# A decoder layer on eight cores: output projection in plain fp32, one activation table set, query norm from a logarithm, new instruction orders

## The chip, the cores and the metric

One Trainium2 chip, eight cores on two dies. Each core computes two of the sixteen batch elements and needs nothing from the others. The metric is device time in microseconds of the slowest core; the profile is that of the slowest core of one execution.

## What is computed

The reference is one post-norm decoder layer. Shapes per core: two batches of 256 rows by 256 columns.

```python
# L0_attn: 16 heads of 64, window 128 with one window back, rotary
qkv = x @ W_qkv
...
attn = jax.nn.softmax(sim, axis=-1)
out = jnp.einsum('bhwij,bhwjd->bhwid', attn, bv)
...
return out @ W_out
# L0_xattn: one head of 256 over the context
...
# L0_ffn: 16 heads of 16 with normed queries, gates over the heads
q_norm = q / jnp.linalg.norm(q, axis=-1, keepdims=True)
q_scaled = (q_norm + query_embedding[None]) * jax.nn.softplus(temperature)[None]
attn = jnp.einsum('bhqd,bhkd->bhqk', q_scaled, k) / math.sqrt(hd)
...
x = _layernorm(x + _L0_attn_ref(x, L0_attn_W_qkv, L0_attn_W_out), axis=-1)
x = _layernorm(x + _L0_xattn_ref(x, ctx_1024, ctx_1024, ...), axis=-1)
x = _layernorm(x + _L0_ffn_ref(x, ...), axis=-1)
```

## The kernel before

The kernel is one program of five instruction streams, one for each engine: TensorE, VectorE, ScalarE, GpSimd (POOL) and SyncE (SP), which issues every transfer. The order of the steps on each engine is written out by hand in `ORDER`, one list for each engine. A step is name:batch:index. Semaphores join the engines; a step stands still until what it waits for is there, and everything behind it on its engine with it. PSUM is a ring of seven banks that the steps take in TensorE's order, and an eighth bank, `y_bank`, that sums the output projection.

The steps of a batch. `unit` computes a 256-column piece of q or k, or half of v, as three products of split fp32r halves (high x high, high x low, low x high); `split` makes the halves of the weights, the high one on ScalarE, the low one on VectorE. For q and k VectorE rotates and POOL adds, and `pack` moves the result. `scores`, `mask` (VectorE), `exp` (ScalarE), `norm` (reciprocal on VectorE, scaling on POOL), `turn` (transpose on TensorE, copy on ScalarE) and `values` are the windowed attention, two heads a step. `values` leaves a pair of heads in a bank: ScalarE copies it as `o_high` (L970), VectorE takes the difference as `o_low` (L1160), and `y` (L714) multiplies both with `wout_high` and `wout_low`, six fp32r products of 128x128 by 256 columns for each pair of heads, eight pairs a batch. `split_out` makes these two parts of the output weights, in two halves (L930 on ScalarE, L1155 on VectorE), from the staged weights in `m_probs`.

`z1` adds the projection to x and takes the moments, `x1T` to `cross_values` are the cross attention (`fold`, `fold_bias`, `g`, `brow`, `xv` prepare it), `z2` ends it. `fq`, `fk`, `fv` are the projections of the third part. The query norm then is: a square on ScalarE, a reduction on VectorE, a first guess from the bit pattern (L1384), three Newton steps of three small instructions, a product with the scale of the head (L1399), the product with the queries (L1404) and the addition of the scaled embedding (L1406). `fqT` and `fkT` transpose, ScalarE takes the high part (L903), VectorE the low part (L1121), POOL copies the high part again (`again_q`, `again_k`), and SP stacks the parts, four transfers each of q and k for a batch (`stack_q`, `stack_k`, L439). `m_scores`, `m_max` (VectorE, L1241), `m_turn` (whose row SP puts into the stack, L503), `m_again`, `m_exp` (L1061), `m_values` and `m_back` are the third attention; `gate`, `factor`, `ffn`, `sum3`, `norm3` the end.

`soft` computes softplus of the temperatures: an exponential and a logarithm on ScalarE (L935), 13 small steps on VectorE and the scaling of the embedding (L1196); its input comes with `vectors`, loaded after the first `pack`. `warm` and `warm_again` are products of a constant tile into `y_bank`, two a step, that nobody reads.

## Time and profile before

| | |
|---|---|
| time, median of 3 runs | 188.56 us (186.78 to 191.74) |
| profiled execution, its own time | 189.75 us |
| its span (slowest core, core 5) | 187.9 us |
| spans of the eight cores | 182.4 to 187.9 us |

The profile counts from the first instruction. PE is TensorE's products, PEld its weight loads, DVE VectorE, ACT ScalarE, POOL GpSimd, SPq the issues of transfers by SyncE. L714 is line 714 of the kernel. A product of fp32 operands that are not fp32r stands in the profile as two instructions. Matmuls overlap, so the durations of single ones add up to more than the time from one to the next; the chain and the starts give the latter. PE's idle time of a merged row is that before its first instruction.

### The profile page before, as it was taken

What the parts mean: (1) busy time and instruction counts of PE and PEld (TensorE: products, weight loads), DVE (VectorE), ACT (ScalarE), POOL (GpSimd) and SP (SyncE); (2) the same over time, 40 slices, a digit from 0 to 9 for tenths busy, and PEclk for the clock granted to TensorE, in tenths of its full rate; (3) what the DMA queues carried; (4) which work ended last, traced back from release to release, by engine and by line L of the source; (5) the groups of instructions that cost most, each with busy time, mean ns of one, the idle gap of its engine ahead of it and who ended that gap; (6) DMA issues with size and microseconds to landing.
All of it is one profiled execution on the core that took longest, in us unless ns stands there. A gap on an engine that the chain in (4) does not pass through costs nothing.

```text
span 187.9 us, 3976 instructions; the slowest of 8 cores (182.4 to 187.9 us)
## 1 busy us (share of the span) xinstructions
PE 171.7 (91%) x1292; PEld 130.4 (69%) x1292; DVE 131.8 (70%) x424; ACT 102.5 (55%) x289; POOL 64.9 (35%) x110
## 2 busy tenths in 40 slices
PE   2679899996999999699999999999998858999999
PEld 0559788883979897598888997776775334565653
DVE  0477897959986522594989884899888782837571
ACT  4237368870999268919468864333465251885100
POOL 2023779686327501246744914300306100000210
PEclk9999999999999699999999999999999996999999
DMA  5898766568930400013160003950005882000101
GB/s 130 262 293 239 223 170 171 171 142 234 233 125 0 112 3 0 3 46 69 56 147 21 5 0 68 198 130 1 4 5 107 167 178 54 2 4 0 59 0 56
DMA packets 13204, 18.28 MB, mean 97 GB/s; under 512 B 1088, under 2 KB 8320, under 8 KB 13184
## 3 DMA queue, kind: packets, MB, share of 16 engines
q1 hardware_dynamic: 13184, 18.03, 38.3%
q8 instruction: 11, 0.18, 0.4%
q14 instruction: 9, 0.07, 0.1%
HBM read 9.08 MB, written 0.52 MB: 51 GB/s over the span
## 4 chain that ended last, share of the span: by engine, by line
PE 63%; DMA 14%; ACT 7%; DVE 6%; issue 4%; SPq 3%; POOL 2%; ACTq 0%; DVEq 0%
PE y_bank L624 7%; PE y_bank L714 6%; PE bank L653 5%; PE bank L663 5%; PE bank L686 4%; DMA qk_t<-qk_rot 4%; PE bank L601 4%; DMA v<-in_w_qkv 4%; PE bank L864 4%; PE bank L592 4%; DMA wqkv_high<-wqkv_low 3%; PE bank L698 3%; PE bank L675 2%; PE bank L584 2%; ACT m_probs L1061 2%
## 5 line engine op out<-in xcount | busy, mean ns | idle before, releaser
L540 POOL TENSOR_SCALAR probs<-probs,row_inv 128x128 f32<-128x128 f32 x64 | 27.5, 449 | 39.8 <-DVE row_inv L1232 39.7
L951 ACT ACTIVATE probs<-scores,neg_max 128x128 f32<-128x128 f32 x64 | 28.4, 453 | 3.7 <-DVE neg_max L1223 3.6
L532 POOL TENSOR_TENSOR qk_rot<-qk_rot,rope_sin 128x512 f32<-128x512 f32 x16 | 22.1, 1388 | 17.1 <-DVE rope_sin L1211 17.0
L1241 DVE TENSOR_REDUCE m_max<-bank 128x2 f32<-128x512 f32 x32 | 20.3, 684 | 6.4 <-PE bank L832 6.2
L1223 DVE CUSTOM_DVE_ANT_0 scores<-bank,mask_s 128x128 f32<-128x128 f32 x64 | 19.3, 351 | 4.9 <-ACT probs L951 3.9
L1061 ACT ACTIVATE m_probs<-bank 128x512 f32<-128x512 f32 x32 | 16.8, 604 | 5.4 <-PE bank L850 4.2
L653 PE MATMUL bank<-x_t_high,wqkv_high 128*128 128x256 f32 x64 | 14.0, 301 | 6.0 <-DVE wqkv_low L1150 4.2
L516 POOL TENSOR_SCALAR var_eps<-moments 128x2 f32<-128x2 f32 x6 | 1.7, 279 | 51.4 <-DVE moments L1100 51.3
L624 PE MATMUL y_bank<-warm_tile 128*128 128x512 bf16 x72 | 18.1, 386 | 1.0 <-POOL warm_tile L522 1.0
L963 ACT ACTIVATE probs_t<-bank 128x384 f32<-128x384 f32 x32 | 13.8, 491 | 4.8 <-PE bank L686 3.9
L653 PEld LDWEIGHTS bank<-x_t_high,wqkv_high 128*128 128x128 f32 x64 | 10.4, 197 | 8.2 <-DVE wqkv_low L1150 5.5
L1210 DVE TENSOR_TENSOR qk_rot<-bank,rope_s 128x512 f32<-128x512 f32 x16 | 11.0, 687 | 5.2 <-PE bank L653 3.5
L686 PE MATMUL bank<-ident,probs 128*128 128x128 f32 x96 | 13.5, 275 | 0.1
L653 PE MATMUL bank<-x_t_low,wqkv_high 128*128 128x256 f32 x64 | 13.2, 288 | 0.0
L653 PE MATMUL bank<-x_t_high,wqkv_low 128*128 128x256 f32 x64 | 13.2, 288 | 0.0
L951 ACT ACTIVATION_READ_ACCUMULATOR probs<-scores,neg_max 128x1 f32 x64 | 12.6, 196 | 0.0
L686 PEld LDWEIGHTS bank<-ident,probs 128*128 128x128 f32 x96 | 10.8, 141 | 1.4 <-issue 1.0
L714 PE MATMUL y_bank<-wout_high,o_high 128*128 128x256 f32 x32 | 10.3, 322 | 1.6 <-DVE wout_low L1155 1.4
L970 ACT ACTIVATE o_high<-bank 128x256 fp32r<-128x256 f32 x16 | 6.1, 381 | 10.3 <-PE y_bank L714 6.1
L624 PEld LDWEIGHTS y_bank<-warm_tile 128*128 128x128 bf16 x72 | 6.6, 98 | 7.2 <-POOL warm_tile L522 1.0
L1160 DVE TENSOR_TENSOR o_low<-bank,o_high 128x256 fp32r<-128x256 f32 x16 | 6.4, 416 | 7.2 <-ACT o_high L970 7.1
L1211 DVE TENSOR_TENSOR rope_sin<-bank,rope_s 128x512 f32<-128x512 f32 x16 | 10.9, 681 | 0.0
(210 smaller groups left out, 405.9 us busy)
## 6 DMA issues: line engine op xcount, KB each, us to landing
qk_t<-qk_rot SPq DMA_DIRECT2D x16, 256.0 KB, 3.8
wqkv_high<-wqkv_low SPq DMA_DIRECT2D x8, 256.0 KB, 4.3
v<-in_w_qkv SPq DMA_DIRECT2D x2, 512.0 KB, 8.7
m_probs<-in_w_out SPq DMA_DIRECT2D x1, 1024.0 KB, 8.2
fk_parts<-wqkv_low SPq DMA_DIRECT2D x4, 256.0 KB, 4.9
fq_parts<-wqkv_low SPq DMA_DIRECT2D x4, 256.0 KB, 4.6
vectors_s<-in_vectors SPq DMA_DIRECT2D x1, 784.5 KB, 6.5
cross_ws<-in_cross_w SPq DMA_DIRECT2D x1, 768.0 KB, 8.2
```

Source lines behind the costliest of these rows:

```text
L532: nc.gpsimd.tensor_tensor(tile, tile, both(rope_sin[n % 2]), ALU.add).then_inc(rot_done, 1)
L540: ins = nc.gpsimd.tensor_scalar(tile, tile, row_inv[:, n % STAT_SLOTS, t:t + 1], 1.0, ALU.mult, ALU.mult)
L624: nc.tensor.matmul(y_bank[:, :].rearrange("p (r c) -> p r c", c=P), warm_tile[:, :], warm_tile[:, :].rearrange("p (r c) -> p r c", r=1).to ...
L653: ins = nc.tensor.matmul(bank[:, half * N:(half + 1) * N], (wqkv_high, wqkv_low)[w][:, k, at:at + P], (x_t_high, x_t_low)[mine][:, k, :], ...
L686: ins = nc.tensor.transpose(bank[:, j * P:(j + 1) * P], probs[:, n % P_SLOTS, j * P:(j + 1) * P], ident[:, :])
L714: ins = nc.tensor.matmul(y_bank[:, t * C:(t + 1) * C], (o_high, o_low)[mine][:, i % O_SLOTS, t * P:(t + 1) * P], (wout_high, wout_low)[w][ ...
L951: ins = nc.scalar.activation(probs[:, n % P_SLOTS, lo:hi], scores[:, n % S_SLOTS, lo:hi], ACT.Exp, bias=neg_max[:, at, t:t + 1], scale=-1. ...
L963: nc.scalar.activation(probs_t[:, n % PT_SLOTS, :], ring.bank("turn", b, h)[:, 0:3 * P], ACT.Copy).then_inc(turned_done, 1)
L1061: nc.scalar.activation(m_probs[:, n % MP_SLOTS, :], ring.bank("m_again", b, m)[:, :], ACT.Exp)\
L1210: nc.vector.tensor_tensor(qk_rot[:, group % ROT_SLOTS, :, n % 2, :], both(ring.bank(*step)), cos, ALU.mult)
L1223: ins = nc.vector.tensor_tensor_reduce(out=scores[:, n % S_SLOTS, lo:hi], in0=ring.bank("scores", b, h)[:, lo:hi], in1=mask_s[:, lo:hi], s ...
L1241: nc.vector.tensor_reduce(m_max[:, quad % 2, at:at + 2], both(ring.bank("m_scores", b, m)), AX.X, ALU.max, negate=True).then_inc(m_max_don ...
```

## The change

The output projection uses the weights and the values as they are, in fp32: one tile `wout`, loaded directly, one tile `o_rows` of three slots, copied by ScalarE alone; a `y` step is two fp32 products. `split_out` and VectorE's `values` steps are gone. ScalarE loads one table set at its start that has both the exponential and the logarithm. Softplus comes first on VectorE; the temperatures and the query embedding come in `columns_s`, a transfer that now stands behind the first piece of the weights. The query norm is exp(-0.5 ln(sum of squares)) on ScalarE (`qlog`), one Newton step and the head's scale in four instructions on VectorE; the embedding is added behind the transpose, by columns, in ScalarE's and VectorE's copies of `fqT`. All five orders are new; of them the diff below shows the lines that the prediction speaks of.

```diff
-NEWTON_STEPS = 3
-NEWTON_OPS = 1 + 1 + 3 * NEWTON_STEPS + 1
-RSQRT_MAGIC = float(0x5F3759DF)
+NEWTON_OPS = 4
...
-O_SLOTS = 2
+O_SLOTS = 3
...
     "tensor": """
-        warm:0:0 unit:0:0 unit:0:1 warm:0:1 warm:0:2 unit:0:2 unit:0:4 unit:0:3 unit:0:5 unit:0:6 scores:0:0
...
-        warm_again:0:23 warm:0:10 warm:0:11
+        warm:0:0 warm:0:1 warm:0:2 warm:0:3 unit:0:0 unit:0:1 warm:0:4 unit:0:2 unit:0:3 unit:0:4 unit:0:5 unit:0:6
+        unit:0:8 scores:0:0 scores:0:1 unit:0:7 unit:0:10 unit:0:9 unit:0:11 turn:0:0 scores:0:2 scores:0:3 unit:1:0
...
+        warm:0:6 m_values:1:3 warm_again:0:9 m_back:1:3 warm_again:0:10 hT:1:0 gate_logits:1:0 warm_again:0:11
+        warm_again:0:12 ffn:1:0 warm:0:7 warm_again:0:13 warm_again:0:14 warm:0:8 warm_again:0:15 warm_again:0:16
+        warm_again:0:17 warm_again:0:18 warm_again:0:19 warm_again:0:20 warm:0:9 warm:0:10 warm_again:0:21
+        warm_again:0:22 warm_again:0:23 warm:0:11
...
     "vector": """
-        xT:0:0 split:0:0 split:0:1 unit:0:0 split:0:2 unit:0:1 split:0:3 split:0:4 split:0:5 split:0:6 unit:0:3
...
-        values:1:4 values:1:5 fkT:0:0 fqT:0:0 values:1:6 values:1:7 fv:0:0 z1:1:0 m_max:0:0 m_max:0:1 rowb:1:0
-        norm1:1:0 cross_scores:1:0 m_max:0:2 xv:1:0 cross_norm:1:0 m_max:0:3 m_max:0:4 z2:1:0 x2T:1:0 m_max:0:5
-        norm2:1:0 fq:1:0 fk:1:0 squares:1:0 newton:1:0 newton:1:1 newton:1:2 scaled:1:0 fkT:1:0 fv:1:0 fqT:1:0
...
+        soft:0:0 xT:0:0 split:0:0 split:0:1 unit:0:0 split:0:2 split:0:3 unit:0:1 split:0:4 unit:0:3 split:0:5
...
+        split:0:12 z2:0:0 x2T:0:0 soft:0:2 fq:0:0 norm2:0:0 norm:1:5 squares:0:0 mask:1:6 newton:0:0 scaled:0:0
...
+        cross_scores:1:0 m_max:0:3 xv:1:0 cross_norm:1:0 m_max:0:4 norm1:1:0 m_max:0:5 z2:1:0 x2T:1:0 m_max:0:6
+        norm2:1:0 fq:1:0 squares:1:0 fk:1:0 newton:1:0 scaled:1:0 fkT:1:0 m_max:0:7 fqT:1:0 m_back:0:0 fv:1:0
...
     "sync": """
-        pack:0:0 load:0:0 pack:0:1 xT:0:0 pack:0:2 load:0:1 pack:0:3 load:0:2 pack:1:0 load:0:3 load:0:4 pack:1:1
-        cT:0:0 pack:1:2 pack:1:3 z2:0:0 stack_k:0:0 stack_q:0:0 stack_q:0:1 stack_k:0:1 stack_q:0:2 stack_k:0:2
-        stack_k:0:3 m_turn:0:0 m_turn:0:1 m_turn:0:2 stack_q:0:3 stack_k:1:0 stack_q:1:0 stack_q:1:1 stack_k:1:1
-        m_turn:0:3 stack_k:1:2 stack_q:1:2 stack_q:1:3 m_turn:1:0 stack_k:1:3 m_turn:1:1 m_turn:1:2 m_turn:1:3
+        xT:0:0 pack:0:0 load:0:0 pack:0:1 pack:0:2 load:0:1 pack:0:3 load:0:2 pack:1:0 pack:1:1 load:0:3 load:0:4
+        pack:1:2 cT:0:0 pack:1:3 z2:0:0 stack_q:0:0 stack_k:0:0 stack_q:0:1 stack_k:0:1 stack_k:0:2 stack_q:0:2
+        stack_q:0:3 stack_k:0:3 m_turn:0:0 m_turn:0:1 m_turn:0:2 stack_k:1:0 stack_q:1:0 m_turn:0:3 stack_k:1:1
+        stack_q:1:1 stack_k:1:2 stack_q:1:2 m_turn:1:0 stack_k:1:3 stack_q:1:3 m_turn:1:1 m_turn:1:2 m_turn:1:3
...
-        wout_high, wout_low = (sb(n, P, PAIRS, C, dtype=F32R) for n in ("wout_high", "wout_low"))
+        wout = sb("wout", P, PAIRS, C)
...
+                    if i == 0:
+                        sp.dma_start(columns_s[:, :], bias_columns).then_inc(columns_loaded, 16)
...
-                        sp.dma_start(columns_s[:, :, :], bias_columns).then_inc(columns_loaded, 16)
                     elif name == "load" and i == 1:
-                        sp.dma_start(wout_staged, w_out.rearrange("(k p) n -> p k n", p=P)).then_inc(wout_loaded, 16)
+                        sp.dma_start(wout[:, :, :], w_out.rearrange("(k p) n -> p k n", p=P)).then_inc(wout_loaded, 16)
...
-                        if b == 0:
-                            pe.wait_ge(wout_low_done, i // half_pairs + 1)
-                        pe.wait_ge(o_high_done, b * PAIRS + i + 1)
-                        pe.wait_ge(o_low_done, b * PAIRS + i + 1)
+                        if b == 0 and i == 0:
+                            pe.wait_ge(wout_loaded, 16)
+                        pe.wait_ge(o_done, b * PAIRS + i + 1)
                         if b and i == 0:
                             pe.wait_ge(z_done[0], b)
                         for t in range(T):
-                            for j, (mine, w) in enumerate(SPLIT_PRODUCTS):
-                                ins = nc.tensor.matmul(y_bank[:, t * C:(t + 1) * C],
-                                                       (o_high, o_low)[mine][:, i % O_SLOTS, t * P:(t + 1) * P],
-                                                       (wout_high, wout_low)[w][:, i, :],
-                                                       start=(i == 0 and t == 0 and j == 0),
-                                                       stop=(i == PAIRS - 1 and j == 2), skip_group_check=True)
+                            ins = nc.tensor.matmul(y_bank[:, t * C:(t + 1) * C], o_rows[:, i % O_SLOTS, t * P:(t + 1) * P],
+                                                   wout[:, i, :], start=(i == 0 and t == 0), stop=(i == PAIRS - 1),
+                                                   skip_group_check=True)
                         ins.then_inc(y_ready, 1)
...
+                act.preload_act_table_set("natural_log_exp_and_others")
...
-                        nc.scalar.activation(o_high[:, i % O_SLOTS, :], ring.bank(*step)[:, 0:N], ACT.Copy)\
-                            .then_inc(o_high_done, 1)
+                        nc.scalar.activation(o_rows[:, i % O_SLOTS, :], ring.bank(*step)[:, 0:N], ACT.Copy)\
+                            .then_inc(o_done, 1)
...
+                    elif name == "qlog":
+
+                        act.wait_ge(newton_done, b * NEWTON_OPS + 1)
+                        nc.scalar.activation(q_inv[:, :], q_ss[:, :], ACT.Ln).then_inc(q_log_done, 1)
+                        act.wait_ge(q_log_done, b + 1)
+                        nc.scalar.activation(q_inv[:, :], q_inv[:, :], ACT.Exp, scale=-0.5).then_inc(q_rough_done, 1)
...
-                        copy(fq_high[:, :, :], step, fq_high_done)
+                        act.wait_ge(qe_scaled, 1)
+                        biased(fq_high, step, column["qe"], fq_high_done)
...
-                    elif name == "split_out":
-
-                        pairs = slice(i * half_pairs, (i + 1) * half_pairs)
-                        dve.wait_ge(wout_high_done, i + 1)
-                        nc.vector.tensor_tensor(wout_low[:, pairs, :], wout_staged[:, pairs, :],
-                                                wout_high[:, pairs, :].bitcast(F32), ALU.subtract).then_inc(wout_low_done, 1)
-                    elif name == "values":
-
-                        dve.wait_ge(o_high_done, b * PAIRS + i + 1)
-                        nc.vector.tensor_tensor(o_low[:, i % O_SLOTS, :], ring.bank(*step)[:, 0:N],
-                                                o_high[:, i % O_SLOTS, :].bitcast(F32), ALU.subtract).then_inc(o_low_done, 1)
...
-                        n = 2 + 3 * i
-                        if i == 0:
-                            squared(b, 1)
-                            newton(b, 2, nc.vector.tensor_scalar(q_inv[:, :].bitcast(I32), q_ss[:, :].bitcast(I32), -0.5,
-                                                                 RSQRT_MAGIC, ALU.mult, ALU.add))
-                        squared(b, n)
-                        newton(b, n + 1, nc.vector.scalar_tensor_tensor(q_step[:, :], q_inv[:, :], -0.5, q_inv[:, :],
-                                                                        ALU.mult, ALU.mult))
-                        squared(b, n + 1)
-                        newton(b, n + 2, nc.vector.tensor_tensor(q_step[:, :], q_step[:, :], q_ss[:, :], ALU.mult))
-                        squared(b, n + 2)
-                        newton(b, n + 3, nc.vector.scalar_tensor_tensor(q_inv[:, :], q_step[:, :], 1.5, q_inv[:, :],
-                                                                        ALU.add, ALU.mult))
-                        if i == NEWTON_STEPS - 1:
-                            dve.wait_ge(qe_scaled, 1)
-                            squared(b, n + 3)
-                            by_t = q_inv[:, :].rearrange("p (t h) -> p t h", t=T)
-                            scale = head_scale[:, :].rearrange("p (o h) -> p o h", o=1).to_broadcast([P, T, H3])
-                            newton(b, n + 4, nc.vector.tensor_tensor(by_t, by_t, scale, ALU.mult))
+
+                        dve.wait_ge(q_rough_done, b + 1)
+                        dve.wait_ge(qe_scaled, 1)
+                        by_t, scaled_t = (tile[:, :].rearrange("p (t h) -> p t h", t=T) for tile in (q_inv, q_scaled))
+                        scale = head_scale[:, 0:H3].rearrange("p (o h) -> p o h", o=1).to_broadcast([P, T, H3])
+                        newton(b, 2, nc.vector.scalar_tensor_tensor(q_step[:, :], q_inv[:, :], -0.5, q_inv[:, :],
+                                                                    ALU.mult, ALU.mult))
+                        mark(nc.vector.tensor_tensor(scaled_t, by_t, scale, ALU.mult))
+                        squared(b, 2)
+                        newton(b, 3, nc.vector.tensor_tensor(q_step[:, :], q_step[:, :], q_ss[:, :], ALU.mult))
+                        squared(b, 3)
+                        settled()
+                        newton(b, 4, nc.vector.scalar_tensor_tensor(q_scaled[:, :], q_step[:, :], 1.5, q_scaled[:, :],
+                                                                    ALU.add, ALU.mult))
                     elif name == "scaled":
 
                         squared(b, NEWTON_OPS)
-                        inv = q_inv[:, :].rearrange("p (t h o) -> p t h o", t=T, o=1).to_broadcast(per_head)
-                        mark(nc.vector.tensor_tensor(by_head(fq), by_head(fq), inv, ALU.mult))
-                        settled()
-                        nc.vector.tensor_tensor(fq[:, :, :], fq[:, :, :], rows_of(row["qe"]), ALU.add).then_inc(fq_done, 1)
+                        inv = q_scaled[:, :].rearrange("p (t h o) -> p t h o", t=T, o=1).to_broadcast(per_head)
+                        nc.vector.tensor_tensor(by_head(fq), by_head(fq), inv, ALU.mult).then_inc(fq_done, 1)
...
-                        low_part(fq_low, step, fq_high, fq_high_done, fq_low_done)
+                        dve.wait_ge(fq_high_done, b + 1)
+                        dve.wait_ge(qe_scaled, 1)
+                        for k in range(KC):
+                            ins = nc.vector.scalar_tensor_tensor(
+                                fq_low[:, k, :], both(ring.bank(*step))[:, k, :], column["qe"][:, k:k + 1],
+                                fq_high[:, k, :].bitcast(F32), ALU.add, ALU.subtract)
+                        ins.then_inc(fq_low_done, 1)
```

## Rows read from the trace of the kernel before

**Rows 1.** the page, part 1: busy time of each engine, its share, instructions.
```profile
PE 171.7 (91%) x1292; PEld 130.4 (69%) x1292; DVE 131.8 (70%) x424; ACT 102.5 (55%) x289; POOL 64.9 (35%) x110
```

**Rows 2.** chain that ended last: start, us, engine and line; y, then cross_scores.
```profile
69.85 0.71 PE y_bank L714 x6
...
87.30 1.73 PE bank L776 x8
```

**Rows 3.** timeline, 32 to 62 us: start, us, engine, instruction, [idle before <-releaser].
```profile
43.03 3.30 DVE L1155 TENSOR_TENSOR wout_low<-m_probs,wout_high 128x1024 fp32r<-128x1024 f32 x1
...
46.38 0.39 PE L714 MATMUL y_bank<-wout_high,o_high 128*128 128x256 f32 x1 [1.44 <-DVE wout_low L1155]
```

**Rows 4.** timeline, 69 to 82 us, ScalarE and TensorE.
```profile
74.18 1.28 ACT L935 ACT_TABLE_LOAD   x1
...
75.71 1.28 ACT L951 ACT_TABLE_LOAD   x1
...
79.26 0.47 PE L653 MATMUL bank<-x_t_high,wqkv_high 128*128 128x256 f32 x2 [1.66 <-DVE o_low L1160]
```

**Rows 5.** busy us by stage: PE, PEld, DVE, ACT, POOL; clock, DMA share, GB/s.
```profile
119.00:145.00 26.00, 25.36 (x189) 17.98 (x188) 22.93 (x61) 12.07 (x29) 5.86 (x9) 1.00 0.31 65
145.00:157.00 12.00, 8.22 (x72) 4.40 (x74) 8.82 (x19) 4.09 (x10) 1.34 (x2) 0.96 0.80 165
```

**Rows 6.** groups by line and shape: busy us, mean ns | idle before, releasers.
```profile
L935 ACT ACTIVATE soft<-soft 128x16 f32<-128x16 f32 x2 | 0.5, 227 | 0.0
...
L908 ACT ACTIVATE g_t<-bank,bias_fold 128x256 f32<-128x256 f32 x4 | 1.7, 466 | 3.4 <-PE bank L610 3.4
...
L903 ACT ACTIVATE wqkv_low<-bank 128x512 fp32r<-128x512 f32 x6 | 3.6, 598 | 4.1 <-DMA fq_parts<-wqkv_low 2.2 <-PE bank L584 2.0
...
L1241 DVE TENSOR_REDUCE m_max<-bank 128x2 f32<-128x512 f32 x32 | 20.3, 684 | 6.4 <-PE bank L832 6.2
...
L1160 DVE TENSOR_TENSOR o_low<-bank,o_high 128x256 fp32r<-128x256 f32 x16 | 6.4, 416 | 7.2 <-ACT o_high L970 7.1
...
L1115 DVE SCALAR_TENSOR_TENSOR fq<-bank,rstd,vectors_s 128x256 f32<-128x256 f32 x4 | 1.7, 476 | 0.0
```

**Rows 7.** timeline of VectorE, query norm of the second batch.
```profile
137.88 0.18 DVE L1384 TENSOR_SCALAR q_inv<-q_ss 128x32 int32<-128x32 int32 x1
...
140.43 0.69 DVE L1404 TENSOR_TENSOR fq<-fq,q_inv 128x512 f32<-128x512 f32 x1
141.16 0.69 DVE L1406 TENSOR_TENSOR fq<-fq,vectors_s 128x512 f32<-128x512 f32 x1
141.77 0.68 DVE L1121 TENSOR_TENSOR wqkv_low<-bank,wqkv_low 128x512 fp32r<-128x512 f32 x1
```

**Rows 8.** timeline of SP's queue, 135 to 162 us: stacking transfers.
```profile
139.57 0.60 SPq L439 DMA_DIRECT2D fq_parts<-wqkv_low  x1
142.53 4.75 SPq L439 DMA_DIRECT2D wqkv_high<-wqkv_low  x4
```

**Rows 9.** timeline of TensorE, 116 to 176 us: two idle times.
```profile
144.30 0.50 PE L850 MATMUL bank<-fq_parts,fk_parts 64*128 64x256 f32 x4 [0.42 <-ACT h_sums L1069]
...
155.94 0.67 PE L832 MATMUL bank<-wqkv_high 63*128 63x256 f32 x4 [2.67 <-DMA wqkv_high<-wqkv_low]
```

**Rows 10.** timelines of TensorE and of SP's queue at the end.
```profile
179.33 8.36 PE L624 MATMUL y_bank<-warm_tile 128*128 128x512 bf16 x38
...
184.32 0.38 SPq L509 DMA_DIRECT2D out<-z  x1
```

**Rows 11.** timeline of TensorE, 57 to 66 us.
```profile
57.35 1.92 PE L744 MATMUL bank<-columns_s,cross_ws 128*128 128x1 f32 x16
...
60.37 3.44 PE L592 MATMUL bank<-cross_ws,c_t 128*128 128x256 f32 x8
```

**Rows 12.** span and mean granted clock of the profiled core.
```profile
core 5: 187.9 us, clock 0.982
```

**Rows 13.** timeline, first exponential of ScalarE.
```profile
22.77 0.41 ACT L951 ACTIVATE probs<-scores,neg_max 128x128 f32<-128x128 f32 x1 [2.75 <-DVE neg_max L1223]
```

142 lines of the change are left out of this document (66 added, 76 removed).

## The prediction

> **What bounds the kernel now.** I read the page's shares first. TensorE is busy 91% of the span, and no other engine passes 70% [rows 1], so each term below is asked one question: does it add TensorE work, or does it end a time in which TensorE waits? Next I read the timeline of TensorE for gaps that the trace gives a cause. Between 13 and 119 us there are two large ones: 1.44 us before the first output product, whose releaser is the split of the output weights on VectorE [rows 3], and 1.66 us near 79 us, while ScalarE sits in two table loads [rows 4]. The other gaps of that stretch are below one us. Then I read the table by stage. From 119 us on TensorE still looks full, but some of its products are warm fillers, VectorE is busy 22.93 of 26.00 us, and from 145 to 157 us TensorE has only 8.22 of 12.00 us while the DMA engines stand at 0.80 [rows 5]. There the second batch's stacking transfers set the pace: the last one ends an idle time of 2.67 us [rows 9]. Last, the end of the chain: warm products follow the last feed-forward product.
>
> **The profiled run.** Its span is 187.9 us and its own time 189.75 us, 1.19 us above the median of 188.56 us. The sum is made on its rows; the core profiled is the slowest, with a mean clock of 0.982 [rows 12], so I carry the differences to the median.
>
> **Output products.** One y step was six split products and took 0.71 us back to back. In plain fp32 it is two products of 128x128 against 256 columns. The kernel has such products already: the eight instructions of one cross_scores step are four plain products in 1.73 us, 0.4325 us each [rows 2]. Two are 0.865 us, so a step costs 0.155 us more, and sixteen steps 2.5 us. Bounds: 0, if every step falls where TensorE would wait, and 2.5 us. I take 2.5, as TensorE is nearly full where these steps lie. The row of the change in cost can be set against a rule. The Trainium skill ("FP8 and Floating Point Precision", TensorE Precision Notes) says that true FP32 is four passes through the array, where the split here has three. Counted by passes a step would be 0.71 x 4/3 = 0.95 us, the term 3.8 us, and the sum below 1.3 us worse; the trace shows cheaper passes for plain products, and the row decides.
>
> **No splits of weights and values.** Gone from VectorE are two weight splits, the first of which took 3.30 us [rows 3], and sixteen value splits of 0.416 us, 6.7 us together [rows 6]; ScalarE loses two copies of the weights. The 1.44 us before the first y step go away with the split. What is late next is ScalarE's copy of the values, which had been made long before; so I take the whole 1.44 (bounds 0 and 1.44). Three slots instead of two let ScalarE run one pair further ahead; that makes nothing earlier on TensorE by itself, and I count 0.
>
> **One table set, softplus first.** Two loads of 1.28 us and two 0.227 us activations leave ScalarE's queue in front of the exponentials [rows 4, 6]. TensorE's 1.66 us there are put down to the last value split, which stood behind the exponentials on VectorE; both causes go. I take 1.66 (bounds 0 and 1.66, as the exponentials behind still take their time). The eleven small VectorE steps of softplus's end move to where VectorE waits for the query product. At the start, two small VectorE steps now stand ahead of the first split and wait for a small new transfer. Its issue pushes the weight transfers behind it on SP by about the 0.4 to 0.6 us that an issue takes there [rows 8, 10]. Unit 0:1's rotation now follows one more split of 128x512, 0.68 us for an operation of that size [rows 7], and TensorE takes one more value unit, about a us, before the first scores. The first exponential, at 22.77 us [rows 13], comes later by up to 2.2 us (the three together), while TensorE has that unit done. For TensorE I count 0, with 0 and 2.2 as bounds. SP's second load of the input moves ahead of the first pack; it waits for the low part of x, which is written before the first unit, so nothing behind it is held.
>
> **Query norm.** In the second batch the eleven small steps run from 137.88 to 140.43 us, 2.55 us, followed by the scaling and an addition that starts at 141.16 and hands over at 141.77 us [rows 7]. New: a logarithm and an exponential on ScalarE at about 0.227 us each [rows 6], hidden while VectorE sums the key rows (two of 0.476 us). ScalarE stands at the logarithm until VectorE has reduced the squares, with the exponentials of the second stage queued behind; at 12.07 busy of 26.00 us [rows 5] it makes that up. Then four small steps, about 0.93 us at the old spacing (2.55/11), and the scaling. The addition (about 0.61 us) moves into the transposed copy, which as two biased halves costs 2 x 0.466 - 0.598 = 0.33 us more on ScalarE, and 2 x 0.476 - 0.68 = 0.27 us more on VectorE [rows 6, 7]. So VectorE's path to the low part of the keys is 2.55 - 0.93 + 0.61 = 2.2 us shorter. Against it, the new order puts one more step of maxima, two reductions of 0.684 us [rows 6], ahead of the second batch's z2; part of it fills short waits, so I take 1.0. About 1.2 us remain. The transfers of the stacking, which begin at 142.53 us and are issued back to back [rows 8], move by about that, and so should the wait of 2.67 us [rows 9]: I take 1.0, with 0 and 2.67 as bounds.
>
> **SP's order.** stack_q:0:3 now goes before the row transfers of m_turn. Before, it stood behind three of them and was issued at 139.57 us [rows 8]; ScalarE's copy of the second batch's queries waited 2.2 us for its landing [rows 6], and so did what stood behind: the copy of h_sums that TensorE then waited for, 0.42 us [rows 9]. I take 0.42. On POOL the bias addition of the first batch moves ahead of a softmax scaling; POOL is busy 35% of the span [rows 1] and hides it.
>
> **The end.** Thirty-eight warm products follow the last feed-forward product, 8.36 us, to 187.69 us; the output transfer is issued at 184.32 us [rows 10]. Now thirty-two follow, but four more stand ahead of that product. Those four are hidden by the gate's small steps only just. Net two products less at 8.36/38 = 0.22 us: 0.45 us (bounds 0 and 1.2).
>
> **Sum.** +2.5 - 1.44 - 1.66 - 1.0 - 0.42 - 0.45 = -2.5 us. From the median, 188.56 - 2.5 = 186.1 us. VectorE's other relief, about 10 us of splits, should also remove a few gaps under 0.5 us that I cannot price singly; I take 0.3 us more: **185.8 us**, 1.5% less. On this execution's own time it would be 189.75 - 2.8 = 187.0 us.
>
> **The rivals.**
> 1. *The gaps come back elsewhere.* If the two gaps of rows 3 and 4 only mark where TensorE runs ahead of the softmax work, the wait moves to the next turn or scores step. For it: ScalarE's exponentials and VectorE's masks are as long as before. Against: VectorE loses 10 us around them. Sum: +2.5 - 1.0 - 0.42 - 0.45 = +0.6, 189.2 us.
> 2. *The softmax chain starts late and sets the pace* (the slower one). The place is 13 to 30 us: first exponentials 2.2 us later, and everything to the first z1 stays that late, so that nothing of 1.44 and 1.66 comes back: +2.5 + 2.2 - 1.0 - 0.42 - 0.45 = +2.8, 191.4 us. It decides from the point where TensorE, after the first scores, finds no unit left to fill. For it: the first exponential waited 2.75 us for its maximum [rows 13]. Against: TensorE keeps four units to fill with.
> 3. *The wait for the stacking goes wholly, and the clock stays up.* The profiled core ran eight instructions of the cross values' product in 3.44 us [rows 11], against 1.73 us for eight alike at full speed [rows 2]: that stretch is the lower level, 1.2 GHz, after a run of one-column products (1.92 us for sixteen [rows 11]). With the whole 2.67, half of y hidden in waits, and none of that stretch's 1.7 us, the sum is +1.25 - 1.44 - 1.66 - 2.67 - 0.42 - 0.45 - 1.7 = -7.1, 181.5 us; without the clock's part 183.2 us. The Trainium skill ("TensorE: Matmul & The Clock Gate", Why this matters for your kernels) says that idle gaps between bursts of matmuls put the clock back to half, by which shorter gaps would bring this; the trace shows the like after one-column products, which the change keeps.
>
> **How the numbers follow.** The forecast, with its own range of 183.5 to 188, 0.50. Rival 1 0.17, rival 2 0.14, rival 3 0.19. The 8-in-10 range goes from 182 to 189.5 us; it leaves out rival 2 and the lower end of rival 3. Two per cent, about what a measurement of this kernel tells from no change, are 184.8 and 192.3 us. Faster: rival 3 whole and 0.21 of the forecast, 0.40. Slower: rival 2 lies 0.9 us short of the bound; I give 0.08 to its upper part and 0.04 to half-speed stretches in new places, 0.12. Same: 0.48.
>
> **What would show it.** A y step at 0.86 us of TensorE, four instructions. No idle of 1.4 us ahead of y:0:0, no table load after the first, ScalarE without the long wait at 75 us. The stacking of the second batch issued about a us earlier against z1 of that batch, and less than 2 us of idle before its last scores. Wrong would make it: y steps beyond 1 us, a new idle time over 1 us in TensorE between 20 and 119 us, a first exponential at 25 us with waits behind it, or half-speed stretches in other places.

## The result and the profile after

| | before | after |
|---|---|---|
| time, median of 20 runs | 188.75 us | 185.81 us (184.78 to 188.69) |
| ratio to before, 95% interval | | 0.987 (0.984 to 0.991) |
| profiled execution, its own time | 189.75 us | 184.79 us |
| its span (slowest core) | 187.9 us | 183.0 us (core 7) |

The forecast was 185.8 us, within 2% of before, and so it came. In some executions two or more cores of a die ran at a mean granted clock of 0.80 to 0.90; the ratios leave those out, and where core spans are given below they are medians over all cores with a mean clock over 0.955.

What the profile was to show, step by step. The page's first part, and from the chain that ended last (start, us, engine and line) a y step:

```profile
PE 172.8 (94%) x1260; PEld 130.5 (71%) x1260; DVE 122.8 (67%) x392; ACT 99.8 (55%) x291; POOL 63.0 (34%) x110
```
```profile
71.09 0.86 PE y_bank L708 x4
```

TensorE is busier than in [rows 1] in a shorter span, VectorE has 9 us less. A y step takes four instructions and 0.86 us, against 0.71 [rows 2], as forecast from the cross scores' products. The waits of [rows 3] and [rows 4] and the two table loads are gone.

Timelines of the start (VectorE, TensorE, SP's queue, ScalarE) and of the one new long wait ahead of y's end:

```profile
6.50 0.18 DVE L1151 TENSOR_SCALAR soft<-columns_s 128x18 f32<-128x18 f32 x1 [6.50 <-DMA columns_s<-in_bias_columns]
...
6.80 0.68 DVE L1138 TENSOR_TENSOR x_t_low<-x_in,x_t_high 128x512 fp32r<-128x512 f32 x1
...
18.32 1.27 SPq L481 DMA_DIRECT2D qk_t<-qk_rot  x2
...
21.91 0.74 PE L659 MATMUL bank<-wqkv_high,x_t_high 128*128 128x512 f32 x2 [0.59 <-DVE wqkv_low L1144]
...
23.52 0.49 PE L669 MATMUL bank<-qk_t 64*128 64x128 f32 x4
...
25.27 0.40 ACT L938 ACTIVATE probs<-scores,neg_max 128x128 f32<-128x128 f32 x1 [1.05 <-DVE neg_max L1205]
...
98.52 0.66 PE L580 MATMUL bank<-ident,z 128*128 128x128 f32 x4 [0.79 <-DVE z L1322]
```

VectorE stands at its first step until the head columns land, and the first exponential comes 2.5 us later than in [rows 13], slightly beyond the bound of 2.2. At 98 us TensorE waits for the first batch's z2, which it did not before; the other cores show the same wait.

Busy time by stage (columns as in [rows 5]), then timelines of the second batch's query norm on VectorE and of its stacking on SP's queue:

```profile
119.00:145.00 26.00, 25.85 (x187) 17.78 (x187) 22.40 (x55) 11.76 (x30) 3.11 (x6) 1.00 0.32 67
145.00:157.00 12.00, 11.50 (x113) 7.20 (x114) 8.78 (x21) 7.74 (x17) 1.85 (x2) 1.00 0.74 161
```
```profile
140.08 0.18 DVE L1368 SCALAR_TENSOR_TENSOR q_step<-q_inv 128x32 f32<-128x32 f32 x1
...
140.75 0.69 DVE L1381 TENSOR_TENSOR fq<-fq,q_scaled 128x512 f32<-128x512 f32 x1
141.62 0.69 DVE L1115 TENSOR_TENSOR wqkv_low<-bank,wqkv_low 128x512 fp32r<-128x512 f32 x1 [0.18 <-ACT wqkv_low L895]
...
142.40 2.59 SPq L436 DMA_DIRECT2D wqkv_high<-wqkv_low  x2
```

From the first small step to the keys' low part it is 1.54 us, against 3.89 in [rows 7]. TensorE has 11.50 of the 12 us from 145 on, against 8.22 [rows 5]; the wait of 2.67 us [rows 9] is not there. That wait was a property of the profiled core: the other seven cores of the kernel before wait 0.8 to 1.3 us in its place, and all eight wait 0.9 to 1.0 us some 6 us ahead of it. After the change no core has a wait over 0.4 us between 119 and 165 us. The end (timelines of TensorE and SP's queue), and the stretch of one-column products:

```profile
175.70 7.07 PE L620 MATMUL y_bank<-warm_tile 128*128 128x512 bf16 x32
...
179.99 0.38 SPq L505 DMA_DIRECT2D out<-z  x1
```
```profile
56.47 1.95 PE L736 MATMUL bank<-columns_s,cross_ws 128*128 128x1 f32 x16 [0.33 <-ACT cross_ws L965]
58.28 0.58 PE L739 MATMUL bank<-columns_s,xbq_wide 128*128 128x1 f32 x4
...
59.94 1.07 PE L694 MATMUL bank<-probs_t,v 128*64 128x256 f32 x4
```

The four products that take 0.60 to 0.65 us in the cores that keep their clock take 1.07 here: from 60 to 62 us the granted clock is 0.50, the lower of the two levels, as in [rows 11].

Where the time went, in us, medians over the eight cores of the start of each event in the profiled execution (z1 by its first moments). The last three columns are runs told below: *computing only* is b_all, *and stacking early* b_all_sp, *two halves, spread* hybrid_spread.

| event (batch) | before | after | computing only | and stacking early | two halves, spread |
|---|---|---|---|---|---|
| first scores | 21.1 | 23.8 | 21.1 | 21.9 | 21.7 |
| z1 (0) | 82.0 | 77.4 | 79.3 | 79.9 | 78.8 |
| end of the last y (1) | 117.3 | 118.6 | 116.7 | 117.2 | 116.2 |
| fq (1) | 132.1 | 134.2 | 131.5 | 132.1 | 132.4 |
| first stacking issue (1) | 141.5 | 141.2 | 140.3 | 140.9 | 139.5 |
| last m_scores | 159.4 | 159.1 | 160.7 | 158.7 | 157.4 |
| end of the last ffn | 175.5 | 174.4 | 176.9 | 174.8 | 172.7 |
| last output issue | 180.6 | 178.8 | 181.9 | 179.9 | 177.0 |
| span | 184.1 | 181.8 | 185.5 | 183.5 | 179.8 |

Up to the last y the changed kernel is 1.3 us behind. This is not all loss: its TensorE list has `brow:1:0`, four products of 0.9 us together, ahead of the last y, and the four other lists have it behind. All its gain comes after fq of the second batch: 2.3 us to the stacking (medians of each core's difference: 9.4 to 7.1), and 0.8, 0.7 and 0.6 us in the last three stages.

### The profile page after: what moved, and what is told of

Read it like the earlier page. It is cut to its first block, busy times and chain, and to the rows that moved or that the text cites. A ratio compares the mean times of both kernels' runs of the same rounds, so it can differ in the third digit from the quotient of the medians.

```text
span 183.0 us, 3873 instructions; the slowest of 8 cores (180.3 to 183.0 us)
## 1 busy us (share of the span) xinstructions
PE 172.8 (94%) x1260; PEld 130.5 (71%) x1260; DVE 122.8 (67%) x392; ACT 99.8 (55%) x291; POOL 63.0 (34%) x110
## 4 chain that ended last, share of the span: by engine, by line
PE 62%; DVE 15%; DMA 10%; issue 4%; ACT 3%; POOL 2%; SPq 2%; ACTq 0%; DVEq 0%
PE y_bank L620 6%; PE y_bank L708 6%; DMA qk_t<-qk_rot 5%; PE bank L649 5%; PE bank L694 4%; PE bank L597 4%; PE bank L682 4%; PE bank L588 4%; DVE wqkv_low L1144 4%; PE bank L856 3%; PE bank L824 3%; DVE rope_sin L1193 3%; PE bank L580 3%; DMA columns_s<-in_bias_columns 3%; DMA wqkv_high<-wqkv_low 2%
## 5 line engine op out<-in xcount | busy, mean ns | idle before, releaser
L536 POOL TENSOR_SCALAR probs<-probs,row_inv 128x128 f32<-128x128 f32 x64 | 26.4, 432 | 35.6 <-DVE row_inv L1214 35.6
L620 PE MATMUL y_bank<-warm_tile 128*128 128x512 bf16 x72 | 19.9, 408 | 1.0 <-POOL warm_tile L518 1.0
L708 PE MATMUL y_bank<-wout,o_rows 128*128 128x256 f32 x64 | 16.3, 383 | 0.0
L682 PEld LDWEIGHTS bank<-ident,probs 128*128 128x128 f32 x96 | 11.3, 145 | 1.6 <-issue 0.8
L708 PEld LDWEIGHTS y_bank<-wout,o_rows 128*128 128x128 f32 x64 | 11.2, 190 | 1.5 <-ACT o_rows L957 0.5
L694 PE MATMUL bank<-probs_t,v 128*64 128x256 f32 x64 | 10.8, 417 | 0.1
```

The lines of the kernel that those rows point to most:

```text
L536: ins = nc.gpsimd.tensor_scalar(tile, tile, row_inv[:, n % STAT_SLOTS, t:t + 1], 1.0, ALU.mult, ALU.mult)
L620: nc.tensor.matmul(y_bank[:, :].rearrange("p (r c) -> p r c", c=P), warm_tile[:, :], warm_tile[:, :].rearrange("p (r c) -> p r c", r=1).to ...
L682: ins = nc.tensor.transpose(bank[:, j * P:(j + 1) * P], probs[:, n % P_SLOTS, j * P:(j + 1) * P], ident[:, :])
L694: nc.tensor.matmul(out_rows[e][:, 0:N], v[e][:, 0, :], tiles[e][:, 0:N], start=True, stop=False)
L708: ins = nc.tensor.matmul(y_bank[:, t * C:(t + 1) * C], o_rows[:, i % O_SLOTS, t * P:(t + 1) * P], wout[:, i, :], start=(i == 0 and t == 0) ...
```

## The experiments

### The late start

a_soft: the head step later on VectorE and ScalarE.

```diff
 vector
-soft:0:0 xT:0:0 split:0:0 split:0:1 unit:0:0 split:0:2 split:0:3 unit:0:1 split:0:4
+xT:0:0 split:0:0 split:0:1 unit:0:0 split:0:2 split:0:3 unit:0:1 soft:0:0 split:0:4
```

> The changed kernel with one edit: VectorE's first head step stands behind the rotation of unit 0:1, and ScalarE's exponential of it behind split 0:7, so nothing at the start waits for the head columns. In the trace of the changed kernel VectorE waits 6.50 us for that transfer, starts the low part of x at 6.80 us (before: 4.63 us), the first product runs at 8.14 us and the first scores at 23.52 us (median of the cores 23.8, before 21.1). Theory: the head step made the start late and the lost time is carried through to the end; first product at about 6 us, first scores 1 to 2.5 us earlier, time 183.5 to 184.8 us. Rival one: the weight transfers set the first scores (the v columns are split at 11.32 us, when they land, against about 10.4 us before), the first product moves and the scores do not; time 185.4 to 186.2 us. Rival two: the scores come earlier, but the softmax chain and the values wait again further on, so that the last y step does not move; the same time, with the last y still at about 118.6 us.

Ratio 0.993 (0.988 to 0.999), core span 183.3 against 182.4 us of the changed kernel. The first product starts at 6.4 us (median), and nothing is gained. The theory fell, and the ratio is above what both rivals had.

a_start: the whole start nearer to before.

```diff
 vector
-soft:0:0 xT:0:0 ... split:0:2 split:0:3 unit:0:1 split:0:4
+xT:0:0 ... split:0:2 unit:0:1 split:0:3 soft:0:0 split:0:4
 tensor
-unit:0:8 scores:0:0 scores:0:1 unit:0:7
+scores:0:0 scores:0:1 unit:0:8 unit:0:7
 sync: columns_s issued behind the identity
```

> The changed kernel with the start put back in the order of the kernel before, in four edits: the head columns' transfer is issued behind the identity's, VectorE's head step stands behind split 0:3, the rotation of unit 0:1 stands ahead of split 0:3, and the scores of pair 0 and 1 stand ahead of the products of unit 0:8. Moving the head step alone brought the first product to 6.4 us and left the first scores at 24 us or later, with no gain in time. In the changed kernel the first transfer of rotated queries and keys is issued at 18.32 us (before: 16.0 us) and unit 0:8 runs from 21.91 to 23.5 us ahead of the first scores. Theory: these two set the late first scores, and the late scores are carried through to the end; first scores at 21 to 22 us, ratio to the kernel before 0.972 to 0.980. Rival: first scores at 21 to 22 us, but the work ahead of z1 has slack for it: last y and the end unmoved, ratio 0.984 to 0.992.

Ratio 0.997 (0.992 to 1.003), worse than the theory and the rival had it; core span 182.45 us, as in the changed kernel. First scores at 22.4 us, but the first exponential at 26.0: VectorE's list still has splits and rotations ahead of the first mask, so the first exponential did not follow the first product or the first scores. What an earlier first exponential would bring in these orders was not tried.

### The computing parts, alone and together, in the orders of before

b_y32: y alone (the change's lines for `y`, `values`, `wout`, and both `split_out` gone).

```diff
-for j, (mine, w) in enumerate(SPLIT_PRODUCTS): ... (o_high, o_low)[mine] ... (wout_high, wout_low)[w]
+nc.tensor.matmul(..., o_rows[...], wout[:, i, :], ...)
```

> The kernel before with one part of the change: y in plain fp32, without the splits of the output weights and without VectorE's low parts of the values (two value slots, as before). Theory, by the terms of the prediction: 16 steps at 0.865 instead of 0.71 us cost 2.5 us and the wait for the weights' low part gives back 1.44 us: about 189.8 us against 188.75. Rival one: the wait comes back behind another releaser: 191.2 us. Rival two: VectorE, freed of 16 times 0.416 us and of two splits of 3.3 us, feeds the scores earlier and the products close up: 187.5 us or less.

Ratio 0.996 (0.991 to 1.001), core span 184.1 against 184.8 us: neither the 189.8 of the terms nor rival one's 191.2; rival two's 187.5 (0.993) lies inside the interval. Last y at 117.4 us, as before. The wait of [rows 3] is gone, and the wait of [rows 4] has moved and shrunk. TensorE, core 3:

```profile
81.97 0.52 PE L684 MATMUL bank<-ident,probs 128*128 128x128 f32 x3 [0.97 <-DVE rope_sin L1188]
```

It waits there with the table loads still on ScalarE. Two waits of 1.44 and 1.66 less one of 0.97 give 2.1 of the 2.5 us that y costs back. From the first scores to the last y it is even 0.7 us shorter (95.0 against 95.7 us, in the cores that keep their clock near 60 us), where the terms had 1.06 us more; what gives the rest is not settled.

b_table: tables alone.

```diff
+act.preload_act_table_set("natural_log_exp_and_others")
 for step in order["scalar"]:
```

> The kernel before with one part of the change: one table set loaded at the start, so ScalarE's two later table loads of 1.28 us each should be gone. Theory: the wait of 1.66 us ahead of the y step at 79.26 us goes with them: about 187.1 us against 188.75. Rival: the y step then waits for the next thing in the same place (the values' low part or z1's other inputs), and the time is 188.4 to 189.0 us.

Ratio 0.989 (0.979 to 0.999, over two executions), core span 182.65 against 184.8 us. 2.1 us, where the term had 1.66; from the first scores to the last y it is 1.9 us shorter (93.8 us in the one core that keeps its clock near 60 us, against 95.7 before). The wait of [rows 4] is gone, the one of [rows 3] stays.

b_tn: tables and query norm.

```diff
+act.preload_act_table_set(...)
-squares:b:0            newton:b:0 newton:b:1 newton:b:2 scaled:b:0   (VectorE)
+squares:b:0 qlog:b:0   (ScalarE)      newton:b:0 scaled:b:0   (VectorE)
```

> The kernel before, in its own orders, with two parts of the change: one table set loaded at the start, and the query norm from a logarithm with one Newton step and the embedding added as a column. The tables alone measured 0.989. Theory one, the terms of the prediction: the norm adds 1.0 us of gain, ratio 0.983. Theory two, from the run with the former norm in the changed kernel (1.015 against 0.987): the norm is worth 3 to 5 us wherever it stands, ratio 0.965 to 0.975. Rival: in the orders of before m products hide the norm path, and nothing is added: 0.987 to 0.991. From fq of batch 1 to the first stacking transfer: about 7 us against 9.4 us by both theories.

Ratio 1.015 (1.004 to 1.026), core span 186.6 us: the shorter norm costs 4 us in these orders, which none of the three expected. From fq to the stacking 8.9 us, and from there to the last m_scores 21.4 instead of 17.6. Timelines of ScalarE and TensorE and the table by stage, core 6:

```profile
136.75 0.23 ACT L1016 ACTIVATE q_inv<-q_ss 128x32 f32<-128x32 f32 x1 [1.33 <-DVE q_ss L1384]
...
138.37 0.25 ACT L1026 ACTIVATE m_row<-bank 8x128 fp32r<-8x128 f32 x1
...
143.11 0.84 ACT L908 ACTIVATE wqkv_low<-bank,columns_s 128x256 fp32r<-128x256 f32 x2 [3.06 <-DMA fq_parts<-wqkv_low]
...
142.97 0.50 PE L832 MATMUL bank<-fk_parts,fq_parts 63*128 63x256 f32 x4 [0.80 <-issue]
144.37 0.50 PE L850 MATMUL bank<-fq_parts,fk_parts 64*128 64x256 f32 x4 [0.90 <-ACT h_sums L1077]
```
```profile
140.00:145.00 5.00, 3.17 (x34) 1.70 (x26) 2.49 (x6) 1.94 (x6) 1.60 (x3) 1.00 0.51 105
145.00:150.00 5.00, 4.99 (x27) 2.37 (x31) 3.55 (x9) 1.45 (x4) 1.43 (x2) 0.66 0.73 129
```

ScalarE's copy of the queries waits for the landing of the transfer of [rows 8], issued behind m_turn; h_sums stands behind the copy, TensorE waits twice, and the next 5 us have a mean granted clock of 0.66, a part of them at the lower level. All eight cores fall there, in the kernel before none does. The beginning of this chain is on ScalarE. It stands 1.33 us at the logarithm until VectorE has summed the squares, and the row copy of m_turn 0:2 (`m_row`) stands behind the logarithm. Counted from fq of the second batch (medians) that row copy starts at 6.4 us, against 5.6 with the tables alone; the stacking transfer, which stands behind that row in SP's list, is issued at 7.2 against 6.4, and the copy of the queries starts at 11.1 against 10.2. What the norm saved on VectorE there turned into a wait on ScalarE and then for SP. In batch 0 the logarithm costs as well: a copy of the turned softmax stands behind it, TensorE waits 0.74 us for that copy near 106 us, and from the first scores to the last y it is 94.7 us instead of 93.8 (cores that keep their clock near 60 us).

b_all: y, tables and norm together, orders of before.

```diff
-ORDER of the changed kernel, O_SLOTS = 3, columns_s behind the first chunk
+ORDER of before with split_out and VectorE's values taken out, qlog put in; O_SLOTS = 2, columns_s behind vectors
```

> The kernel before, in its own orders, with all of the change but the new orders: y in plain fp32 without splits, one table set, the new query norm. y alone measured 0.996, the tables alone 0.989. Theory: the parts add up and the new orders bring nothing or cost something; ratio 0.970 to 0.980, lower than the changed kernel's 0.987. Rival: the parts need the new orders; ratio 0.987 or more. First scores at about 21 us as in the kernel before.

Ratio 1.006 (1.003 to 1.008), on the rival's side. The last y comes 0.6 us earlier than before, which is +2.5 - 1.44 - 1.66 to the tenth, and partly by luck: y alone and the tables alone missed their terms, and this run has the new norm too, with a wait of 0.59 us behind the logarithm of batch 0. The loss is behind the stacking, in the same place as in b_tn; four of the eight cores lose their clock there.

### SP's order, and the norm put back

b_sp and b_all_sp: one edit, in the kernel before and in b_all.

```diff
-m_turn:0:0 m_turn:0:1 m_turn:0:2 stack_q:0:3 stack_k:1:0
+stack_q:0:3 m_turn:0:0 m_turn:0:1 m_turn:0:2 stack_k:1:0
```

> The kernel before with one edit: the stacking of the last queries of batch 0 is issued ahead of that batch's three transfers of row maxima, not behind the third of them (139.57 us in the trace of before). Prediction: 0.42 us of gain, ratio 0.998. Theory: the rows of fq of batch 1 wait for that transfer (ScalarE's copy of them starts at 142.64 us in the run with the tables alone, their transposes are done at 141.9), so the copy and all behind it moves up by 0.5 to 1.0 us and the former norm is what it then waits for; ratio 0.992 to 0.997. Rival: the products of batch 0 that stand behind the copy wait for the keys' stacking all the same (1.5 us in that run), and nothing moves: 0.998 to 1.002.

> The run with all of the change but the new orders (1.006), and the one edit of SyncE's order: the stacking of the last queries of batch 0 ahead of that batch's three transfers of row maxima. Theory: in the orders of before the shorter norm ends in a wait for that transfer (ScalarE's copy of the rows of fq waited 3.06 us for it, until 143.11 us, in the run with tables and norm); two gaps of 1 us in TensorE follow, and in several cores a stretch of 5 us at a granted clock of 0.5 to 0.7. With the transfer early the copy starts at about 141.5 us, and the norm's gain of 2 us or more appears: ratio 0.975 to 0.987, as the changed kernel. Rival: the other orders matter (softmax, products and rotations of the last phase), and the time stays above 0.995.

b_sp: 0.998 (0.987 to 1.009); core span 184.15 against 184.9 us, and stacking to last m_scores 16.9 instead of 17.5 us: the 0.42 us of the prediction, or a little more, by the spans and stages; the ratio separates neither the theory nor the rival from it. b_all_sp: 0.992 (0.987 to 0.997), core span 183.8 against 185.8 us for b_all: the same edit is worth 2 us there. No core's clock falls between 120 and 180 us, and the copy waits for its transposes alone (ScalarE, core 5); counted from fq it starts at 9.4 us in the median, against 11.1 in b_all (the 143.11 below, in a core whose fq came later, is the figure of b_tn's line by chance):

```profile
143.11 0.84 ACT L901 ACTIVATE wqkv_low<-bank,columns_s 128x256 fp32r<-128x256 f32 x2 [1.37 <-PE bank L581]
```

The last m_scores start 26.4 to 26.9 us after fq, in b_all 27.9 to 29.9. The mechanism is shown: one transfer's place in SP's list takes away the wait, the two gaps and the fall of the clock. The size was overestimated (0.975 to 0.987 expected); the changed kernel's 0.987 has other parts.

a_norm3: the changed kernel with the former norm.

```diff
-qlog:b:0 (ScalarE)  newton:b:0 (four operations)
+newton:b:0 newton:b:1 newton:b:2 (guess and three steps, VectorE)
```

> The changed kernel with the former query norm put back: the integer guess and three Newton steps on VectorE in place of the logarithm, the exponential and one step; the new column add of the query embedding stays. From fq of batch 1 to the first stacking transfer the changed kernel takes 7.0 us and the one before 9.4 us (medians of the cores). Theory: that path sets the start of batch 1's last products, and the difference of about 2.4 us, less what the column add alone saves, comes back: 187.0 to 188.2 us. The prediction's own term had 1.0 us: 186.8 us. Rival: m products of batch 0 hide the path, and the time is within 0.4 us of 185.8 us.

Ratio 1.015 (1.009 to 1.022), core span 187.1 against 182.4 us; more than the theory had. fq to stacking takes 9.0 us instead of 7.1, and TensorE waits where the changed kernel does not (core 5):

```profile
144.18 0.66 PE L582 MATMUL bank<-ident,fq 128*128 128x128 f32 x4 [2.11 <-DVE fq L1388]
```

Batch 0's norm counts too: from the first scores to the last y it is 96.1 us against 94.6 in the changed kernel (cores that keep their clock near 60 us), with a wait of 0.75 us ahead of the transposes of fq. With the wait of 2.11 us the clock falls in five of the eight cores. So the new orders lose with the long norm, and the short norm loses in the old orders as long as that one transfer stands behind m_turn (1.015 and 1.006); with the transfer moved it gains there too (0.992). In the changed kernel the row copy of m_turn 0:2 stands ahead of the logarithm and the transfer ahead of m_turn.

### The end, and a version of two halves

a_tail: without the 32 filler products behind the last ffn.

> The changed kernel without the 32 bf16 filler products behind the last ffn products; they read a constant tile and nobody reads what they write. In its trace they end at 182.77 us, and the last output lands at about 182.2 us. Theory: the end is then the landing of the output, 0.5 to 0.6 us sooner: ratio to the kernel before 0.982 to 0.985 against 0.987. Rival: the time holds a fixed part behind the last instruction that the filler did not set, and nothing moves: 0.986 to 0.989.

Ratio 0.982 (0.964 to 1.000, over two executions), core span 182.45 us: inconclusive. From the last output issue to the end of the span it is 2.6 instead of 3.0 us.

hybrid: b_all_sp's orders to the last y step, the changed kernel's behind it, no filler at the end.

> A kernel of two halves: all three computing parts of the change; up to the last y step of batch 1 the orders of the run with all of the change but the new orders and with the queries' stacking early (0.992), from there on the orders of the changed kernel, without the 32 filler products at the end. Working from medians of the cores: the first half had its last y at 116.7 us in the run with all but the new orders and at 117.2 us with the stacking early, against 118.6 us in the changed kernel; the changed kernel's stages after it (15.6 us to fq, 7.1 to the first stacking, 18.0 to the last m scores, 15.4 to the last ffn products, 4.3 to the first output) and 2.6 us of end in the run without filler give a span of about 180 us against 181.8 and 184.1. Theory: the stages are independent of one another, so the gains of both halves add: ratio 0.970 to 0.980. Rival: the stages after the last y depend on what the first half left undone (rows of k and q of batch 0 late, value copies, transfers), and the time is no better than the changed kernel's: 0.985 or more.

Ratio 0.979 (0.972 to 0.986), core span 181.75 us, at the upper edge of the theory. Four cores lost their clock near 60 us, four between 168 and 174. Table by stage (clock third from the end) and TensorE's timeline, core 0:

```profile
60.00:64.00 4.00, 4.00 (x12) 3.22 (x11) 0.59 (x3) 0.90 (x2) 1.88 (x5) 0.57 0.52 131
...
170.00:174.00 4.00, 3.23 (x18) 2.32 (x19) 1.66 (x13) 0.83 (x2) 0.00 (x0) 0.84 0.19 66
```
```profile
60.35 3.44 PE L587 MATMUL bank<-cross_ws,c_t 128*128 128x256 f32 x8
...
173.42 3.23 PE L587 MATMUL bank<-wp_gate,h_t 128*128 128x256 f32 x8
```

hybrid_spread: two edits against these stretches.

```diff
-values:0:5 turn:0:6 fold_bias:0:0 y:0:3 xv:0:0
+values:0:5 fold_bias:0:0 fold_more:0:1 turn:0:6 fold_more:0:2 fold_more:0:3 y:0:3 fold_more:0:4 xv:0:0
-warm:0:6 m_values:1:3 ... hT:1:0 gate_logits:1:0
+warm:0:6 warm_again:0:13 m_values:1:3 ... hT:1:0 warm_again:0:14 gate_logits:1:0
```

> The two-halves kernel (0.979) with two edits against stretches at half clock. First: the folded biases' 20 products of one column, which stood in one row on TensorE (1.92 and 0.58 us at 57.05 us in core 0), are split into five pieces with turn 0:6 and y 0:3 between them. In the profiles of the changed kernel, of before and of the two-halves kernel alike four of the eight cores then show a granted clock of 0.5 to 0.8 for some 4 us from about 58 us on, and their next eight products of 256 columns take 3.44 us. Second: two filler products each in the waits of 0.55 and 0.77 us ahead of batch 1's last value product and of its gate products, behind which four of the eight cores of the two-halves kernel ran the last products at half clock (8 products in 3.23 us against 1.89). Theory: the row of one-column products and these waits are what the clock falls behind; without them no core falls, the slowest core gains about 2.5 to 3 us: ratio 0.962 to 0.972. Rival: splitting changes nothing about what the engine does in these few us, the clock falls in as many cores, and the ratio stays at 0.975 to 0.982, or rises if the pieces and fillers only delay their followers.

(In the kernel before it was five cores near 60 us, not four.) Time 182.17 us (181.49 to 183.85), ratio 0.970 (0.964 to 0.976): faster than both kernels. No core falls near 60 us or before its last products; behind 175 us, when these are over, all eight do. In all six executions no core's mean clock is under 0.987; in the profiled one of hybrid it goes down to 0.969. Core 1:

```profile
60.00:64.00 4.00, 4.00 (x21) 3.43 (x20) 1.24 (x4) 1.74 (x5) 2.01 (x5) 1.00 0.52 131
...
170.00:174.00 4.00, 3.52 (x20) 2.57 (x20) 2.39 (x18) 0.23 (x1) 0.00 (x0) 1.00 0.18 61
```
```profile
57.20 0.85 PE L681 MATMUL bank<-ident,probs 128*128 128x128 f32 x6
57.89 0.95 PE L734 MATMUL bank<-columns_s,cross_ws 128*128 128x1 f32 x8
...
60.01 1.97 PE L587 MATMUL bank<-cross_ws,c_t 128*128 128x256 f32 x8
...
171.63 1.89 PE L587 MATMUL bank<-wp_gate,h_t 128*128 128x256 f32 x8
```

The same eight products take 1.97 instead of 3.44 us, and 1.89 instead of 3.23. The two edits were not run apart; the stages show each in its own place. For the first this is clear: from the first scores to the last y all eight cores take 94.6 to 94.7 us, where hybrid's take 94.9 to 96.8. For the second it is not: the changed kernel and a_tail have the same waits of 0.55 and 0.77 us in all their cores, and no clock falls between these and the end of the last ffn products. The fall there in four cores of hybrid is shown, what it takes besides the waits is not.

## Why the prediction was right, and where it was not

**Output products, splits, tables: right in sum.** The step cost 0.86 us, and both waits go. The sum was met better than its terms: from the first scores to the last y, y alone is worth -0.7 us where +1.06 was summed, the tables alone -1.9 where -1.66 was, and b_all, with the norm's cost in batch 0, -0.7 where -0.6 was. That these come out within a tenth in the table is partly luck. Rival 1 (the waits come back) is a third true for y alone, where one of 0.97 us appears, and not for the three together. Of the four passes that were weighed against the row, the row was right: 0.86 us and not 0.95.

The Trainium skill ("ScalarE: Activation LUTs", What ACT_TABLE_LOAD costs) has about 1283 ns for a load and about 1380 ns for a drain, 2.66 us a switch. By these figures two switches would be an estimated 5.3 us of ScalarE. The load agrees with the 1.28 us of [rows 4]; the drain does not show. The first load starts at 74.18 us, the second at 75.71, and the exponential behind it starts as that load ends:

```profile
77.00 0.40 ACT L951 ACTIVATE probs<-scores,neg_max 128x128 f32<-128x128 f32 x1
```

So two switches took 2.6 us of ScalarE in this case, and b_table gave back 2.1 us of core span.

**New orders up to the last y: the failed step.** "For TensorE I count 0, with 0 and 2.2 as bounds" was the only price of the new orders before 119 us. The changed kernel has its last y 1.9 us later than b_all, which computes the same in the old orders (118.6 against 116.7). Of these, 0.9 us are `brow:1:0`, moved ahead of the last y; about 1.0 us is loss. Counted by work most of it stands at the start: the first scores come 2.7 us later, of which `unit:0:8`, done ahead of them, is 1.6 us (21.91 to 23.52 us above); from there to the last y it is 94.6 us against 95.0 in the cores that keep their clock near 60 us. That is a count and not a cause shown: neither run that mended parts of the start gained. The wait of 0.79 us for z2 at 98 us, which the prediction did not look for, has a counterpart of 0.59 us in b_all, the one behind the logarithm. Rival 2 had the late exponential right, even slightly more than 2.2 us, and its consequence wrong: the two gaps went all the same.

**Query norm and stacking: right in sum.** The path on VectorE is 2.35 us shorter where 2.2 were forecast, and fq came 0.8 us later against the last y where 1.2 were set against it. Net 1.5 us, where 1.0 was taken; but a part of that is again `brow:1:0`, which left this stage. With it in place (hybrid, 16.1 us from the last y to fq, against 14.7 before) fq comes 1.4 us later, and the net is about 0.9. The bound of 2.67 us, and rival 3's whole use of it, were read off the one core that had it.

**SP's order: right alone, wrong as a separate term.** 0.42 us holds for the kernel before. With the short norm the same edit is worth 2 us, and without it the norm costs 4: the two terms are one. The prediction had the row for it, the copy's wait of 2.2 us [rows 6], and did not ask what that wait becomes when the norm gets shorter. It also wrote that ScalarE, standing at the logarithm, "makes that up". In the old orders it does not: the stand of 1.33 us reaches m_turn, through SP's queue the copy of the queries, and through that TensorE and its clock.

**The end: under-sized.** Last m_scores to ffn 0.8, ffn to output 0.7 and the end 0.6 us sum to 2.1, less 0.5 lost just before; forecast were 0.45 and 0.3. Row by row of the table the change is worth 1.8 us, 2.3 in the median span, and 2.9 in the time of the slowest core; this last difference is not settled. What makes the stage from ffn to output 0.7 us shorter was not tried. So the forecast time was met more closely than its terms, and that is luck: a loss of about 1.0 us before the last y was missed, the stage from the stacking to the last m_scores is 0.5 us longer where 0.42 us of gain was summed, and gains of about 1.4 us at the end were missed too.

**Rival 3's clock.** The stretch at half clock that it priced at 1.7 us was kept by the change, as it said, in four cores of the profile; taken out together with the one at 172 us in another version it was worth 2.25 us of core span (181.75 to 179.5; 1.85 when each is held against the kernel before measured beside it).

## What to carry to other kernels

Orders written out by hand are fitted to the durations they were made for: a shorter step can turn into a wait behind another queue, and so a part's price is that of the part with the order of every queue that its result enters, SP's too. Before pricing a shorter path, look at the wait that ends just behind it, and ask whose landing it is. An engine that stands for another's result holds everything behind it in its list, so a short step put on a second engine is priced with what stands behind it there. Where all cores do the same work, look at which of them lost their clock: before and after, the slowest core is one of those, though not in every run (in b_all_sp it is not). Short runs of very narrow products are a place to look, and to spread.

## What was not expected of the hardware

- The clock of TensorE falls to half behind 20 one-column products in a row, 2.5 us in which the engine counts as busy, in five of the eight cores before, in four after and in hybrid, in one in b_all_sp; with wide products between pieces of the same products (0.85 us of turn 0:6, 1.11 us of y 0:3) it falls in none. Idle time is not needed: the row of [rows 11] has none ahead of it.
- Short waits come before a fall too, but not each time. Behind b_tn's waits of 0.80 and 0.90 us all eight cores fall, behind the like in b_all four, with one of 2.11 us in a_norm3 five; behind waits of 0.55 and 0.77 us four in hybrid and none of sixteen in the changed kernel and a_tail. The Trainium skill ("TensorE: Matmul & The Clock Gate", Why this matters for your kernels) tells of idle gaps between bursts that put the clock back to half; b_tn agrees with it in kind.
- A transfer of 12 KB (the head columns) took 4.74 us from issue to landing at the start, more than the 3.4 us of the 256 KB of weights issued 0.48 us before it and near the 5.1 us of the 256 KB issued 0.51 us behind it.
- The same program differs by up to 3 us between cores at the first scores (20.6 to 23.7 us in b_y32), and by 3.9 us at the last y (115.5 to 119.4).
